# A three-part decoder layer on one core: fixed step tables, 64-row score tiles, paired experts, folded bias, and ScalarE copies

## The edit

- **Fixed tables.** `plan()` is gone. Five tables, one for each engine, name the steps in that engine's order; the table of PE also names the PSUM region of each step. Three regions of two banks (`0`, `1`, `2`) serve all wide steps, `y` and `m` stay. The five orders differ from each other.
- **64-row tiles.** q's stack holds both heads of a pair above each other and no zeros; k's stacks are plain. A step makes two heads at once with two matmuls on rows 0 to 63 and 64 to 127, each writing a bank of its own. Score steps: A 16 (four 256-column matmuls each), B 16, C 32; reductions read 1024 (A, C) or 768 (B) elements.
- **Context stacks by DMA.** The stacks of the context's q and k are no longer made by selections and copies; POOL clears them and DMAs put each of six products into its rows (`ST`, 12 DMAs for k, 12 for q of each batch row, and two for rows of ones, `SO`).
- **Scale in the exponential.** q isn't scaled; the exponential has `scale=SCALE`.
- **Paired experts.** A step `F` makes two experts in one region, one tanh and one product of 512 elements for both, two sums.
- **Folded bias.** The rows of a normalised x sum to zero, so the 128th feature is minus the sum of the others. POOL subtracts the last weight row from the other 127 (`WF`, eight times, and `WG` for the gate), the last row becomes the bias, and x's transpose has a row of ones there. The last rows come by a DMA that repeats them over the partitions. The bias matmul is gone.
- **Work between engines.** ScalarE makes all copies of transposed tiles (`MT`, `YT`, `XT`, `GT`) and of restacked q and k (`RS`). POOL splits the maxima (`MS`) and four of the ten projections (`SPLIT_ON_POOL`; for these ScalarE makes a f32 copy). VectorE keeps the other six, the reductions, the values, the normalising and the expert sums.
- **Small ones.** The selector is written in 12 copies and not 28; the halves of part 2 are added on PE in `YT`; the context projection `KC` stands behind the third score tile.

```
-EVICT = {"kA": "act", "qA": "act", "qB": "act", "kB": "dve", "qC": "act", "kC": "act"}
...
-def plan():
...
+SPLIT_ON_POOL = {('kB', 1), ('qB', 1), ('qC', 0), ('qC', 1)}
+TENSOR = """
+PA.0:0 PA.1:1 RS.qA.0.0:2 RS.kA.0:0 RS.qA.0.1:2 S.A.0.0.0:0 S.A.0.0.1:1 S.A.0.0.2:2 KC:0 S.A.0.0.3:1 S.A.0.1.0:2
+S.A.0.1.1:1 RS.kA.1:0 MT.A.0.0:m S.A.0.1.2:2 RS.qA.1.1:0 S.A.0.1.3:1 RS.qA.1.0:2 S.A.1.1.0:0 U.A.0.0.0:1 S.A.1.1.1:2
...
+PV.A.1.0.0.1: RS.qB.0.0:1 RS.kB.0.0:0 TY.A.1:2 RS.kB.0.1:1 S.B.0.0.0:0 YT.1.0:m S.B.0.0.1:2 WO.1.0:m RS.qB.0.1:0
...
+SCALAR = """
+HI.qA.0 HI.kA.0 HI.qA.1 HI.kA.1 RS.qA.0.0 RS.kA.0 RS.qA.0.1 KC MT.A.0.0 RS.kA.1 RS.qA.1.1 RS.qA.1.0 U.A.0.0.0 MT.A.0.1
...
+GPSIMD = """
+CL.qC CL.kC XR.0.0 CL.vB MS.A.0.0 WF.0 XR.1.0 WF.1 CL.x2T MS.A.0.1 SP.kC.0 MS.A.1.1 CL.vC MS.A.1.0 MK RT.0.0 WF.2 WF.3
+WG SP.qC.0 WF.4 RT.1.0 XR.1.1 MS.B.0.0 SP.kB.1 WF.5 SP.qB.1 SP.qC.1 MS.B.0.1 EN MS.B.1.1 MS.B.1.0 XR.0.1 MS.C.0.1
...
+SYNC = """
+W1.0 W1.1 MT.A.0.0 MT.A.0.1 MT.A.1.1 W1.2 ST.kC.0.1 MT.A.1.0 W1.3 ST.kC.0.0 ST.kC.0.5 ST.kC.0.3 SO W1.4 ST.kC.0.4
+ST.kC.0.2 ST.qC.0.2 ST.qC.0.5 ST.qC.0.4 W1.5 ST.qC.0.1 ST.qC.0.0 ST.qC.0.3 W1.6 MT.B.0.0 ST.qC.1.3 ST.qC.1.4 ST.qC.1.0
...
+        q_stack = {p: sb(f"q_stack_{p}", [P, PAIRS, N], BF16) for p in PARTS}
...
+                    elif part == "B":
+                        k = k_stack_b
+                        for i in range(2):
+                            nc.tensor.matmul(o[:, i * 512:i * 512 + T], q[rows_of(i), pair, q0 + P:q0 + T],
+                                             k[rows_of(i), pair, q0:q0 + T], start=True, stop=False)
+                        for i in range(2):
+                            nc.tensor.matmul(o[:, i * 512 + T:i * 512 + T + P], q[rows_of(i), pair, q0:q0 + P],
+                                             k[rows_of(i), pair, q0:q0 + P], start=False, stop=False)
+                        for i in range(2):
+                            last = nc.tensor.matmul(o[:, i * 512 + P:i * 512 + 3 * P], ident_bf[:],
+                                                    mask_q[:].rearrange("p n k -> p (n k)"), start=False, stop=True)
+                    else:
+                        qt = s[5]
+                        for i in range(2):
+                            last = nc.tensor.matmul(o[:, i * 512:(i + 1) * 512], q[rows_of(i), pair, q0 + qt * P:q0 + (qt + 1) * P],
+                                                    k_stack_c[rows_of(i), pair, b * TC:(b + 1) * TC], start=True, stop=True)
...
-                    nc.tensor.matmul(o, x2T[:, b * T + t * P:b * T + (t + 1) * P], w1T[:, e, :], start=True, stop=False)
-                    last = nc.tensor.matmul(o, bias_sel[:, e, :], b1_stack[:], start=False, stop=True)
+                    for i in range(2):
+                        last = nc.tensor.matmul(o[:, i * 512:(i + 1) * 512], x2T[:, b * T + t * P:b * T + (t + 1) * P],
+                                                w1T[:, 2 * ep + i, :], start=True, stop=True)
...
+                        emptied(A.activation(probs[:, n % NPT, :], o[:], ACT.Exp, scale=SCALE), s)
...
+        @block.gpsimd
...
+                elif kind == "MS":
...
+                    link(G.tensor_copy(hi, rest_of))
+                    link(G.tensor_tensor(rest_of, rest_of, hi, ALU.subtract))
+                    link(G.tensor_copy(mid, rest_of))
+                    G.tensor_tensor(low, rest_of, mid, ALU.subtract).then_inc(s_mpart[mb], 1)
...
+                elif kind == "WF":
...
+                    pool.wait_ge(ld_w1[e], 16)
+                    pool.wait_ge(ld_last[e], 16)
+                    for h in range(2):
+                        cols = slice(h * HF, (h + 1) * HF)
+                        ins = G.tensor_tensor(w1T[0:P - 1, e, cols], w1T[0:P - 1, e, cols], w1_last[0:P - 1, e % 2, cols],
+                                              ALU.subtract)
...
+        @block.sync
...
+                elif kind == "W1":
...
+                    sp.dma_start(w1T[:, e, :], packs["w1T"][:, e * 2 * HF:(e + 1) * 2 * HF]).then_inc(ld_w1[e], 16)
+                    if e >= 2:
+                        sp.wait_ge(s_fold, e - 1)
+                    sp.dma_start(w1_last[:, e % 2, :],
+                                 packs["w1_last"][e * 2 * HF:(e + 1) * 2 * HF].partition_broadcast(P)).then_inc(ld_last[e], 16)
...
+                elif kind == "ST":
...
+                    for i in range(2):
+                        row = HALF * i + D * t
+                        sp.dma_start(dst[row:row + D, :, cols], src[HALF * i:HALF * i + HALF, k, cols]).then_inc(done, 16)
```

More of the change, by code:

```diff
@@ L364, in build @@
+        s_lmax, s_tanh, s_gated, s_fold, s_fin, s_store = map(
+            sem, ("gate_max", "tanh_done", "gated_sum", "experts_folded", "fin_ready", "stored"))
+        s_gate_fold = sem("gate_folded")
+        s_comb = [sem(f"weights_{b}") for b in range(B)]
         block = stack.enter_context(nc.Block())
-        filled = {}
+        taken, filled = {}, {}
+        takes = {r: 0 for r in region}
         fills = {r: 0 for r in region}
@@ L440, in select, with give @@
+                takes[r] += 1
+                taken[name] = (r, takes[r])
+                return region[r]
+            def give(ins, name, of):
+                r = taken[of][0]
+                ins.then_inc(full[r], 1)
+                fills[r] += 1
+                filled[name] = (r, fills[r])
             def select(o, cols, side, j, r, group, values):
                 rows = slice(32 * group, 32 * group + 32)
-                return nc.tensor.matmul(o[:, cols], sel[rows, side, j, r, :], values[rows, :], start=(r == 0), stop=(r == 2))
@@ new lines, in select @@
+                return nc.tensor.matmul(o[:, cols], sel[rows, side, r, j, :], values[rows, :], start=(r == 0), stop=(r == 2))
+            for s in pe_steps:
+                kind = s[0]
+                r = region_of[s]
+                if kind == "PA":
+                    b = s[1]
+                    pe.wait_ge(ld_first if b == 0 else ld_second, 16)
+                    o = take(r, s)
+                    for i, name in enumerate(("qA", "kA")):
+                        give(nc.tensor.matmul(o[:, i * 512:i * 512 + T], w_a[:, i * C:(i + 1) * C], x0T[b],
+                                              start=True, stop=True), (name, b), s)
@@ L591, in _ @@
+                    if (hh, kt) == (0, 0):
+                        wait_emptied(pe, {"A": ("VA",), "B": ("PC", b), "C": ("VC", 1)}[part])
+                        y_open = take(r, name)
+                    for n in range(4) if part == "A" else range(2 * hh, 2 * hh + 2):
+                        if kt % 2 == 0 and (part == "C" or kt == 0):
+                            wait_emptied(pe, ("U", part, b, g, n) + ((kt // 2,) if part == "C" else ()))
                     for j in range(4):
@@ L637, in _ @@
-                    give(last, s)
+                    _, b, cross = s
+                    if not cross:
+                        wait_emptied(pe, ("TY", "A", b))
+                        o = take(r, s)
+                        for i in range(QT):
+                            last = nc.tensor.transpose(o[:, i * P:(i + 1) * P], ytok[:, b, 0, i * C:(i + 1) * C], ident[:])
+                    else:
+                        wait_emptied(pe, ("TY", "B", b))
+                        wait_emptied(pe, ("TY", "C", b))
+                        o = take(r, s)
+                        for i in range(QT):
+                            for k in range(2):
+                                last = nc.tensor.matmul(o[:, i * P:(i + 1) * P], ytok[:, b, k, i * C:(i + 1) * C], ident[:],
+                                                        start=(k == 0), stop=(k == 1))
@@ L868, in _ @@
+                    ins.then_inc(s_xn[(b, cross)], 1)
                 elif kind == "XT":
```

1244 lines of the change are left out of this document (572 added, 672 removed), and 6 rows, old and new, of the table COSTS.

## The computation

```
def layernorm(x):      # over the last axis, eps 1e-5
    ...
# 1 self-attention (part A): 16 heads of 8, ONE head of k and v for all
q = (x @ Wq.T + bq) / sqrt(8); k = x @ Wk.T; v = x @ Wv.T + bv
x = layernorm(x + softmax(q k.T) v @ Wo.T + bo)
# 2 causal attention on x (part B) + attention on the context (part C), 16 heads of 8 each
y = softmax(mask(q k.T / sqrt(8))) v + softmax(qc kc.T / sqrt(8)) vc
x = layernorm(x + y @ Wp + bp)
# 3 eight gated experts, the best two of a softmax gate, weights normalised
for e in range(8):
    a, b = split(x @ W1[e].T + b1[e])          # 256 + 256
    out += ((a * sigmoid(b)) @ Wo.T + bo) * comb[:, e]
x = layernorm(x + out)
```

## The kernel as it stood

| what | value |
|---|---|
| three runs, us | 241.16, 238.19, 243.85; median 241.16 |
| span of the profiled execution (first to last instruction), us | 239.8 |
| the profiled execution's own time | not given; the median is 1.4 us above the span |
| mean granted clock of TensorE | 0.901 of 2.4 GHz |
| instructions | 3861 |
| moved by DMA | 4.70 MB |

### One profiled run, no edit

How to read it: one execution, slowest core, us unless ns; L and a number is a source line. 1 busy time by engine, 2 the same in 40 slices (tenths; PEclk the granted TensorE clock), 3 DMA queues, 4 the chain that set the end, 5 groups by cost and what they waited for, 6 DMA issues and landing times.

```text
span 239.8 us, 3861 instructions
## 1 busy us (share of the span) xinstructions
PE 201.9 (84%) x1346; PEld 93.3 (39%) x1366; DVE 168.7 (70%) x455; ACT 118.8 (50%) x162; POOL 38.3 (16%) x111
## 2 busy tenths in 40 slices
PE   4797879857888997999988899999998999889942
PEld 3631233335535131154454232464455444334321
DVE  7828796656668049378896998986742588997762
ACT  3653056556560581464867882656764423233210
POOL 5698990011000000001100000000000010001111
PEclk9955589999779677699999999999999999999995
DMA  6500000000002003002000200000000000000000
GB/s 139 182 3 3 2 1 1 2 6 3 0 4 90 0 0 92 1 0 92 0 0 4 88 3 2 0 6 1 4 1 5 0 0 0 1 3 11 11 0 22
DMA packets 2826, 4.70 MB, mean 20 GB/s; under 512 B 376, under 2 KB 1328, under 8 KB 2808
## 3 DMA queue, kind: packets, MB, share of 16 engines
q1 hardware_dynamic: 2808, 4.46, 6.5%
HBM read 4.02 MB, written 0.26 MB: 18 GB/s over the span
## 4 chain that ended last, share of the span: by engine, by line
PE 48%; DVE 34%; issue 7%; ACT 4%; DMA 2%; another core or an unknown queue 1%; SPq 1%; POOL 1%; POOLq 0%; DVEq 0%; ACTq 0%
DVE mneg L797 15%; PE y L610 11%; PE t L443 4%; PE t L576 4%; PE w L489 4%; PE t L683 3%; DVE gated L928 3%; PE w L683 3%; PE w L484 2%; PE t L625 2%; PE w L477 2%; DMA q_pairs_a<-mrow 2%; PE t L502 2%; PE t L558 2%; PE m L697 1%
## 5 line engine op out<-in xcount | busy, mean ns | idle before, releaser
L797 DVE TENSOR_REDUCE mneg<-w 128x1 f32<-128x512 f32 (+2 forms) x128 | 78.2, 651 | 32.6 <-PE w L486 13.2
L995 ACT ACTIVATE probs<-t 128x1024 f32<-128x1024 f32 x48 | 48.3, 1024 | 31.2 <-PE t L558 16.6
L1126 POOL TENSOR_SCALAR rstd<-mv 128x2 f32<-128x2 f32 (+1 forms) x8 | 1.8, 222 | 189.8 <-DVE mv L735 189.8
L489 PE MATMUL w<-k_stack_c,q_heads_C 128*128 128x512 bf16 x60 | 23.5, 407 | 4.7 <-DVE mneg L797 3.4
L610 PE MATMUL y<-probs,v_c 128*32 128x256 f32 x256 | 19.4, 389 | 0.0
L576 PE MATMUL t<-q_heads_C,k_stack_c 128*128 128x512 bf16 x59 | 18.0, 380 | 0.9 <-issue 0.8
L1016 ACT ACTIVATE k_stack_c<-t,row_ones 128x1024 bf16<-128x1024 f32 x8 | 8.6, 1111 | 19.0 <-PE t L443 19.0
L683 PE MATMUL w<-w1T,xT 128*128 128x512 f32 x32 | 16.8, 608 | 0.9 <-DVE gated L928 0.9
L477 PE MATMUL w<-k_stack_a,q_pairs_a 128*128 128x512 bf16 x29 | 14.3, 518 | 3.0 <-DVE mneg L797 2.8
L683 PE MATMUL t<-w1T,xT 128*128 128x512 f32 x32 | 16.5, 596 | 0.1
L993 ACT ACTIVATE probs<-t 128x768 f32<-128x768 f32 x16 | 12.8, 810 | 5.9 <-PE t L570 5.7
(11 more groups left out here) (181 smaller groups left out, 334.8 us busy)
## 6 DMA issues: line engine op xcount, KB each, us to landing
w1T<-in_w1T SPq DMA_DIRECT2D x8, 256.0 KB, 3.2
rest<-in_rest SPq DMA_DIRECT2D x1, 772.0 KB, 7.8
bias_row<-in_rows SPq DMA_DIRECT2D x1, 384.0 KB, 6.6
ctx_room<-in_ctx SPq DMA_DIRECT2D x1, 320.0 KB, 6.4
first<-in_first SPq DMA_DIRECT2D x1, 262.5 KB, 2.8
out<-rest SPq DMA_DIRECT2D x4, 64.0 KB, 1.5
first<-in_first SPq DMA_DIRECT2D x1, 128.0 KB, 2.7
q_pairs_a<-mrow SPq DMA_DIRECT2D x8, 6.0 KB
```

The lines of the kernel that those rows point to most:

```text
L489: last = nc.tensor.matmul(o[:], q[:, qt * P:(qt + 1) * P], k_stack_c[:, pair, b * TC:(b + 1) * TC], start=True, stop=True)
L797: emptied(V.tensor_reduce(out=dst, in_=src, axis=AX.X, op=ALU.max, negate=True), s)
L995: ins = A.activation(dst, o[:], ACT.Exp)
```

## Measured

Change in run time: -18.3%.

The change's kernel takes 197.7 us (median of four runs, 194.76 to 198.62), the kernel before 241.92 in the same series; the ratio is 0.817, with a 95% interval of 0.800 to 0.833. The forecast was 183.0, with a range of 171 to 207. The profiled execution is the 198.62 one, span 196.5, so its times lie at the slow end of the four.

The account below looks back on a forecast made before the run. A chain of small steps sets the time before 64 us, TensorE after it. 53 us to the first cross reduction plus 106 us of TensorE at 82% busy (129) is a span of 182, so 183 us; range 171 to 207.

Parts of the forecast that it names:

- the start: Up to the first cross reduction: shorter chains of small steps give -12 us together, so it comes at 53 us.
- PE's work: TensorE from the first cross score tile on: -40 of 153.4 us, then some 7 us of moved value steps, leaving 106.
- Pairs side by side: Cross scores and probabilities: two 64-row matmuls run together, so a pair costs what one costs, 0.22 us at 512 columns.
- The other engines: Busy times after the change: VectorE near 135 us, ScalarE near 110, GpSimd near 60.
- ScalarE's copies are hidden by its idle half: Copies moved to ScalarE cost no time beside its idle half; without that cover some 12 us on its path.
- The context's k: Part C: eight selections of k leave TensorE for DMAs, -6.7 us, and -1.8 for three at half clock.
- The bias term of 7.0: Beside the experts: 32 bias matmuls of 0.22 us leave TensorE, -7.0 us.
- Stacking q "covered, or about 3 us each batch row": Context's q: 12 DMAs per batch row, 10 us, covered by reductions and vector work; without cover about 3 us each.
- Rival 2, the circle of SP and POOL: SyncE waits for folds, GpSimd for weight loads, with shifts and splits behind: slower than before, 247 us; chance 0.05.
- Rival 1's clock: TensorE from the first cross tile: mean clock 0.75 for 0.9, giving 209 us; chance 0.17, shared with pairs in series.
- (b): At the start: context projection behind three score tiles, so the first split of maxima near 16 us, not 22.7: -7.
- Item (a): At the start: scale in the exponential and selector in 12 copies, not 28: at most -1 us, taken as 0.

Follow-up runs that it names:

- The experiment on the fills: The change's kernel with GpSimd's clearing of the context stacks made to wait for the first split of k: 197.4 us, ratio 0.824.

## Looking back

### Why the prediction came out as it did, step by step

The sign was right; the time was 14.7 us too low against the median, and the profiled span shows where: 53 + 106/0.82 = 182 was forecast, 57.5 + 118.95/0.856 = 196.5 measured. So the start cost 4.5 more, PE's work 13/0.82 = 16 more, and the better share (0.856) gave back 6. The share didn't rise because the waits were understood: PE was idle for 20 us where 23 were forecast, and 8 of the 20 are the hole, which no term had. That the time fell inside the range is in part luck.

- **Pairs side by side: right.** 0.32 us for a context step against the forecast's 0.22 + 0.12, 0.59 for a causal one against 0.39 + 0.24. The experiment that issues them twice gives the term its price, 13 to 16 us for 17.6.
- **The other engines: right.** DVE 135.8 (135), ACT 106.8 (110), POOL 56.8 (60); reductions of 1024 elements 1.22 us (1.13), of 768 0.95 (0.90). That ScalarE's copies are hidden by its idle half: right; the text priced them at some 12 us without that cover, and on VectorE they cost 11.
- **PE's work: the sum failed, at the changes of form.** The forecast had 106 us behind the first cross tile; there are 118.95. It counted 32 changes fewer in part C, 16 fewer in part B and 32 new ones at the masks: 16 fewer in all, -1.9 us. In the kernel before, many score and probability tiles stood side by side with no change between them to save. From its timeline of PE, four tiles of 512 columns in 0.88 us, 0.22 each:

```profile
110.49 0.60 PE L576 MATMUL t<-q_heads_C,k_stack_c 128*128 128x512 bf16 x2
110.93 0.59 PE L489 MATMUL w<-k_stack_c,q_heads_C 128*128 128x512 bf16 x2
111.37 0.59 PE L576 MATMUL t<-q_heads_C,k_stack_c 128*128 128x512 bf16 x2
```

  Counted in the timelines from the first cross tile on, neighbours of a different tile shape (`128*128`, `64*128`, `128*32` and so on) are about 104 before and 188 after, some 84 more. At 0.10 us each (the 0.32 above less 0.22) that is an estimate of 8 us more in place of 1.9 less, 10 of the 13. The context's k adds 1.6: its eight selections took 6.9 us in all, half clock included, and 8.5 were taken off. The halves of part 2, now added on PE, add about one more. The half clock explains nothing of it: the mean behind the first cross tile was 0.92, and over the same part of the kernel before, from which the 153.4 come, 0.93 (0.89 and 0.96 in its two stretches). The bias term of 7.0 was right as work (PE is busy 6.7 us longer with the matmuls put back) and wrong as time: 0 taken out before, 2.5 to 5 put back after.
- **Stacking q "covered, or about 3 us each batch row": failed.** SP's issue was right (0.62 measured, 0.8 taken, 12 in 10.2 us), but the landing was left out of the 10 us: 5.8 to 8.3 us behind the last issue, on DMA engines that k's stack and the loads keep busy. The first context tile waited for the last of these until 71 to 79 us in all eight runs with this stacking.
- **Rival 2, the circle of SP and POOL: half a link of it, once.** One fold waited 11.19 us for its last row, and the root behind it stopped DVE and PE. SP waited for no fold: it began to issue each of the eight last rows 0.05 us after the issue of its weights had ended. What was late is the landing, 13.7 us where the text took 3.2. So it is the same missing term as in the stacking of q. The text had seen that the split of maxima stands behind the fold, not that the root does.
- **Rival 1's clock: in part.** The mean was 0.92 behind 57.5 us, not 0.75; the two places at 0.50, 65 to 78 us and the end, are where PE had stood.
- **The start: (b) failed by half.** "First split near 16": PE's table has the context projection ahead of the group's fourth tile, so the first split came at 18.1. The experiment on the fills shows that an earlier selector does not help. Item (a), "at most -1 us, taken as 0", had the sign wrong for the selector: the 12 copies took 3.78 us and the 28 smaller ones 2.54.

On the copies the row shows 3.78 us beside POOL's fills and 1.02 without. The Trainium skill (SBUF — State Buffer, section SBUF: two separate sides) says that VectorE in a two-port mode and GpSimd take one pair of ports as an exclusive lock for a whole instruction, and that the other one waits. By that rule the trace agrees in kind. An estimate by it puts the copies at up to the length of the fills, which ran from 2.1 to 8.3 us; the ten runs with fills beside them have 2.9 to 6.3.

### What to carry to other kernels

When work moves from an engine to DMAs, price the landing as well as the issue, on engines that are busy with whatever else moves at that time, and look for what the same queue and the same in-order engine hold behind it. Where two waits end close to each other, removing either shows nothing; the pair has to be tried together, in a table of four. A change of form is saved only where there was one: count the neighbours in both orders and not the tiles. And a PE term counts in full only in stretches where PE sets the pace: here 13 to 16 of 17.6 us in the score stage, 0 beside the experts of the kernel before.

### What the runs showed of the hardware

- VectorE's bf16 copies (128x32) took 1.02 us for 12 without fills on GpSimd and 2.9 to 6.3 us with them; in three runs the median record of a copy was 5.5 us long, over several fills in a row.
- In some runs the clock column reads 1.00 for the first 35 us, in others 0.50, and the same four 256-column tiles take 0.61 us in both, 0.39 behind it. In these runs the clock at the start is told by the tile and not by the column.
- With the context's q stacked by DMAs, the first context tile could start at 71.0 to 79.3 us in eight kernels of nearly the same order. In the change's run the issue of one 256 KB load took 4.46 us and the landing of another 13.7.
- Between 64-row tiles and full-height or strip tiles a change cost about 0.10 us: 0.32 us for two 512-column tiles side by side and one change, 0.59 for a causal step with two.
